# A recurrence with experts beside it, then attention with experts: routing steps put into the recurrence, expert down products turned, loads and small tables moved

### What is the reference?

```python
# layer 0: s is a recurrence over the 256 tokens of each of the 16 sequences
def step(carry, inp):
    h_ssm, h_rnn = carry
    bxt, dxt, gxt, iht = inp                      # products of x with input weights, made ahead
    h_ssm = silu(h_ssm @ A.T + bxt)               # width 64
    y_ssm = h_ssm @ Cw.T + Cb + dxt
    i_r, i_z, i_n = split(iht); h_r, h_z, h_n = split(h_rnn @ W_hh.T + b_hh)   # width 128 each
    r = sigmoid(i_r + h_r); z = sigmoid(i_z + h_z); n = tanh(i_n + r * h_n)
    h_rnn = (1 - z) * n + z * h_rnn
    return (h_ssm, h_rnn), gxt[:, :1] * y_ssm + gxt[:, 1:2] * (h_rnn @ proj_w.T + proj_b)
# layer 0: f is 8 experts (128 -> 512 -> 128, gelu), top 2 of a softmax, capacity 640 per expert and choice
rank = cumsum(one_hot(topi), axis=0); keep = (rank <= capacity) * one_hot(topi)
h = gelu(einsum('td,edf->etf', xt, W1) + b1); y = einsum('etf,efd->etd', h, W2) + b2
out = einsum('te,etd->td', w, y)
# layer 1: s is attention with 16 heads of 64, f is 160 experts (128 -> 64 -> 128, silu), top 8 of a sigmoid,
# and one shared expert
```

### What does the change do?

- The layer-0 routing is cut into pieces, and one or two of them run on VectorE after each of the first 16 recurrence steps. Its scratch moves out of the history buffer to `second`. Two of its products run inside steps 9 and 10. The scatter starts after step 16, and 56 plain steps stand before the units instead of 40, so 40 follow them instead of 56.
- In the expert units the down product holds the weights and moves the 256 hidden columns. Its transposed result gets its bias, is turned back by two transposes in the first step of the next unit, and is copied out after the second step of it.
- The steps of the units have no fillers.
- The rows gathered from the experts are weighed and added on VectorE, one tile after each of the last 32 steps, instead of on GpSimd.
- The bias of the projection and the rows for the layer-1 slots use products over 128 or 65 rows instead of one row; the slot offsets ride in the product over the tile totals.
- The constants of layer 1 are loaded earlier, in two groups; their preparation, two parts of the variance and a function table are moved ahead. The split of the attention weights goes to ScalarE and GpSimd. The table of expert tiles is made after the first sequence of attention instead of before it. The slots are handed over in four parts.
- The expert bias b2 of layer 0 is loaded as 8 columns instead of being copied to all partitions.

```diff
@@ -26,7 +26,8 @@
 SLOTS0 = 2 * CAP0 * E0
 UNITS0 = 2 * CAP0 // 256
 STEPS_MOE = UNITS0 * E0 * 4
-STEPS_BEFORE = 40
+STEPS_BEFORE = 56
+STEPS_ROUTING = 16
 STEPS_RESIDENT = 0
...
         hist_g = sb("hist_g", [P, B, T + 1])
         hist_s = sb("hist_s", [P, B, T + 1])
-        b2_sb = sb("b2_sb", [P, E0 * P])
+        b2_sb = sb("b2_sb", [P, E0])
+        slots0_yT = sb("slots0_yT", [P, 256])
+        b2_rest = sb("b2_rest", [P, E0 * P - E0 - 256])
         zeros = sb("zeros", [P, 1024])
...
@@ -379,23 +383,28 @@
             for k in range(2):
                 sp.wait_ge(scattered0[k], 16 * NT)
             load_unit(0)
-            sp.sem_inc(y0_stored, 16)
+            for _ in range(2):
+                sp.sem_inc(y0_stored, 16)
             with sp.Fori(0, UNITS0 * E0) as g:
                 sp.wait_ge(x0_turned, g + 1)
                 load_unit((g + 1) % (UNITS0 * E0))
-                sp.wait_ge(y0_out, g + 2)
+                sp.wait_ge(y0_out, g + 3)
                 sp.dma_start(ys0_dram[bass.ds(g * 256, 256), :].rearrange("(s p) d -> p s d", p=P),
                              slots0_y[:, :, :]).then_inc(y0_stored, 16)
 
+            sp.wait_ge(x0_in, 16 * (UNITS0 * E0 + 1))
+            sp.wait_ge(acc_final, NT)
+            for dst, src in ((rT, router), (rrow, router_row), (jcol[:, :], jcols), (sel_f, sel_w), (iota[:, :], iotas)):
+                sp.dma_start(dst, src).then_inc(consts_loaded, 16)
+            sp.wait_ge(y_ready, NG)
+            sp.wait_ge(zeroed, 16 * (SLOTS // 1024))
+            for dst, src in ((aw[:, :, :], attn_w.rearrange("p (k n) -> p k n", k=4)),
+                             (acols[:, :, :], attn_cols.rearrange("p (k n) -> p k n", k=2)),
+                             (sg_w[:, :], shared_gate), (sd_w[:, :], shared_down),
+                             (arows[:, :], attn_rows.partition_broadcast(P))):
+                sp.dma_start(dst, src).then_inc(attn_loaded, 16)
...
             pool.wait_ge(rnn_ready, STEPS_RESIDENT + 1)
             for n in range(NT):
                 if n >= 4:
-                    pool.wait_ge(rnn_ready, n * 6 // 5 - 2)
+                    pool.wait_ge(rnn_ready, STEPS_ROUTING + n * 6 // 5 - 2)
                 for k in range(2):
                     if n:
...
-                    .then_inc(acc_final, 1)
-
             for n in range(NT):
                 for k, dst in enumerate((xn_tok, second)):
                     if n:
@@ -513,11 +512,6 @@
                     nc.gpsimd.indirect_dma_start(dst[:, n, :], None, ys0_dram,
                                                  bass.IndirectOffsetOnAxis(ap=slot_from[:, n, k:k + 1], axis=0)) \
                         .then_inc(gathered0[k], 16)
-                if n:
-                    sum_rows(n - 1)
-            for k in range(2):
-                pool.wait_ge(gathered0[k], 16 * NT)
-            sum_rows(NT - 1)
 
             for g in range(NG):
                 tok = slice(512 * g, 512 * g + 512)
...
@@ -527,9 +521,13 @@
                 pool.wait_ge(gated, g + 1)
                 nc.gpsimd.tensor_tensor(x_all[:, tok], x_all[:, tok], sil[:, tok], ALU.add).then_inc(x1_ready, 1)
 
-            pool.wait_ge(slots_ready, 1)
+            w_qk = aw[:, 0:2, :].rearrange("p k n -> p (k n)")
+            pool.wait_ge(wq_scaled, 3)
+            nc.gpsimd.tensor_tensor(w_low[:, :], w_qk, w_qk_high[0].bitcast(F32), ALU.subtract).then_inc(w_split, 1)
+
             pool.wait_ge(zeroed, 16 * (SLOTS // 1024))
             for n in range(NT):
+                pool.wait_ge(slots_ready, n // 8 + 1)
                 for k in range(TOPK1):
                     if n and k % 2 == 0:
...
+                if g in (4, 6):
+                    square(1, squares, g // 2 - 2)
+            nc.scalar.activation(ln_std[:, 0:1], eps_col[:, :], ACT.Sqrt)
+            for c in range(2, 4):
                 square(1, squares, c)
             deviation(1)
-            act.wait_ge(attn_loaded, 16 * 10)
-
-            nc.scalar.mul(acols[:, 0, :], acols[:, 0, :], HD ** -0.5).then_inc(wq_scaled, 1)
-            nc.scalar.mul(aw[:, 0, :], aw[:, 0, :], HD ** -0.5).then_inc(wq_scaled, 1)
             nc.scalar.activation(top8[:, 0, 0:1], eps_col[:, :], ACT.Sigmoid)
             for g in range(NG):
                 act.wait_ge(turned, NG + g + 1)
@@ -669,6 +664,14 @@
             for n in range(NT):
                 act.wait_ge(probs1_mm, n + 1)
                 nc.scalar.activation(comb[:, n, :], ps_rec[n % 2][:, 0:E1], ACT.Sigmoid).then_inc(probs1_ready, 1)
+
+            act.wait_ge(attn_loaded, 16 * 5)
+            nc.scalar.mul(acols[:, 0, :], acols[:, 0, :], HD ** -0.5).then_inc(wq_scaled, 1)
+            nc.scalar.mul(aw[:, 0, :], aw[:, 0, :], HD ** -0.5).then_inc(wq_scaled, 1)
+            act.wait_ge(wq_scaled, 2)
+            nc.scalar.copy(w_qk_high[0], aw[:, 0:2, :].rearrange("p k n -> p (k n)")).then_inc(wq_scaled, 1)
...
-            pe.wait_ge(onehot_ready, 1)
-            nc.tensor.matmul(ps_rec[1][:, :], upper, scr[:, 1024:1536], start=True, stop=True).then_inc(ranks_ready, 1)
-            nc.tensor.matmul(ps_rec[0][:, :], ones, scr[:, 1024:1536], start=True, stop=True).then_inc(ranks_ready, 1)
+            def rank_sums(k):
+
+                pe.wait_ge(routed0, 2)
+                nc.tensor.matmul(ps_up[k][:, :], (ones, upper)[k], scr[:, 1024:1536], start=True, stop=True) \
+                    .then_inc(ranks_ready, 1)
+
...
-                keep_warm(4 if early is None else 1)
+                keep_warm(fillers)
...
+                    pe.wait_ge(y0T_ready, g + 1)
+                nc.tensor.matmul(ps_y[:, 0, 0:256], w2_sb[:, wbuf, j, :], h_sb[:, j % 2, :],
+                                 start=(j == 0), stop=(j == 3)).then_inc(down_done, 1)
+
+            def turn_y(g):
+
+                pe.wait_ge(y0T_ready, g + 1)
+                pe.wait_ge(y0_out, g + 1)
                 for s in range(2):
-                    last = nc.tensor.matmul(ps_y[:, 0, P * s:P * s + P], h_sb[:, j % 2, P * s:P * s + P],
-                                            w2_sb[:, wbuf, j, :], start=(j == 0 and s == 0), stop=(j == 3),
-                                            skip_group_check=True)
-                last.then_inc(down_done, 1)
+                    last = nc.tensor.transpose(ps_y[:, 1, P * s:P * s + P], slots0_yT[:, P * s:P * s + P], ident)
+                last.then_inc(y0_turned, 1)
 
             def unit(g, ep, wbuf):
                 def last_early():
                     down(g, ep, wbuf, 2)
                     turn_rows(g + 1)
 
+                def first_late():
+                    up(g, ep, wbuf, 1)
+                    turn_y(g)
+
                 t = STEPS_BEFORE + g * 4
-                step(t, lambda: up(g, ep, wbuf, 0), lambda: up(g, ep, wbuf, 1))
-                step(t + 1, lambda: up(g, ep, wbuf, 2), lambda: down(g, ep, wbuf, 0))
-                step(t + 2, lambda: up(g, ep, wbuf, 3), lambda: down(g, ep, wbuf, 1))
-                step(t + 3, last_early, lambda: down(g, ep, wbuf, 3))
-
-
-            pe.wait_ge(slots0_ready, 1)
+                step(t, lambda: up(g, ep, wbuf, 0), first_late, 0)
+                step(t + 1, lambda: up(g, ep, wbuf, 2), lambda: down(g, ep, wbuf, 0), 0)
+                step(t + 2, lambda: up(g, ep, wbuf, 3), lambda: down(g, ep, wbuf, 1), 0)
+                step(t + 3, last_early, lambda: down(g, ep, wbuf, 3), 0)
+
+
...
-            with pe.Fori(0, STEPS_BEFORE // 4) as u:
+            for t in range(9):
+                step(t)
+            step(9, lambda: rank_sums(0), fillers=1)
+            step(10, lambda: rank_sums(1), fillers=1)
+            for t in range(11, STEPS_ROUTING):
+                step(t)
+            with pe.Fori(STEPS_ROUTING // 4, STEPS_BEFORE // 4) as u:
                 for j in range(4):
                     step(u * 4 + j)
             turn_rows(0)
@@ -926,6 +947,8 @@
                 for half in range(2):
                     with pe.Fori(0, UNITS0) as i:
                         unit((ep * 2 + half) * UNITS0 + i, ep, half)
+            turn_y(UNITS0 * E0)
+            pe.wait_ge(y0_out, UNITS0 * E0 + 2)
             with pe.Fori((STEPS_BEFORE + STEPS_MOE) // 4, T // 4) as u:
...
                 last.then_inc(y_ready, 1)
 
 
             for g in range(NG):
                 turn(g, 1)
-            pe.wait_ge(attn_loaded, 16 * 10)
+            pe.wait_ge(consts_loaded, 16 * 12)
             pe.wait_ge(bias_split, 1)
             for n in range(NT):
                 pe.wait_ge(xnT_ready, NG + n // 4 + 1)
@@ -975,10 +998,7 @@
                 dst = (ps_rec[n % 2])[:, 0:E1]
                 if n >= 2:
                     pe.wait_ge(place_read, n - 1)
-                nc.tensor.matmul(dst, ones[0:1, :], offs[0:1, :], start=True, stop=False)
-                if n:
-                    nc.tensor.matmul(dst, upper_b[0:NT, n - 1:n].to_broadcast([NT, P]), tile_tot,
-                                     start=False, stop=False)
...
```

(204 more changed lines are left out.)

150 lines of the change are left out of this document (56 added, 94 removed).

### What does the profiler show before the change?

The page is one execution under the profiler, slowest core; times in us unless marked ns, Lnnn a source line. Parts: engine busy times, 40 slices in busy tenths (PEclk is TensorE's granted clock), DMA queues, the critical chain, the costliest instruction groups (busy, mean ns, idle before and its releaser), DMA issues.

```text
span 2061.6 us, 47914 instructions
## 1 busy us (share of the span) xinstructions
PE 1775.4 (86%) x13377; PEld 1473.1 (71%) x13378; DVE 1201.3 (58%) x4522; ACT 979.1 (47%) x3031; POOL 719.9 (35%) x774
## 2 busy tenths in 40 slices
PE   4599999999999997578888888899997887878777
PEld 2266899999997776446666666699996665666656
DVE  4534445454545555656676767656663666666666
ACT  2211344444442223306666666655553656565656
POOL 0155000000006874015656665500002455555552
PEclk9789999999999999759999999999999899898999
DMA  9711011111101110401111111176663111111110
GB/s 344 280 36 38 26 36 36 36 36 36 38 28 28 31 25 1 161 8 42 43 65 41 66 42 66 57 208 196 198 198 102 33 43 39 41 41 42 42 42 26
DMA packets 154506, 149.30 MB, mean 72 GB/s; under 512 B 17043, under 2 KB 134486, under 8 KB 154198
## 3 DMA queue, kind: packets, MB, share of 16 engines
q1 hardware_dynamic: 131828, 100.99, 15.2%
q0 software_dynamic: 21760, 46.18, 7.8%
q10 hardware_dynamic: 866, 1.52, 0.2%
HBM read 70.95 MB, written 77.66 MB: 72 GB/s over the span
## 4 chain that ended last, share of the span: by engine, by line
PE 74%; another core or an unknown queue 7%; DVE 6%; issue 6%; ACT 4%; DMA 1%; DVEq 0%; ACTq 0%; SPq 0%; POOL 0%; POOLq 0%
PE ps_t L1052 7%; PE ps_y L837 6%; PE ps_y L1031 5%; PE ps_rec L988 5%; PE ps_y L895 4%; PE ps_up L886 4%; PE ps_up L1018 4%; PE ps_up L1117 4%; PE ps_t L1134 4%; PE ps_rec L850 3%; PE ps_rec L852 3%; PE ps_rec L1009 3%; PE ps_t L855 3%; PE ps_t L853 3%
## 5 line engine op out<-in xcount | busy, mean ns | idle before, releaser
L550 POOL DMA_INDIRECT rows_g<-ys_dram,slot x256 | 252.7, 987 | 445.6 <-DMA ys_dram<-slots_y 238.9
L538 POOL DMA_INDIRECT xs_dram<-xn_tok,slot x256 | 250.7, 979 | 263.5 <-DVE slot L1501 96.1
L1617 DVE TENSOR_REDUCE negmax<-ps_up 128x2 f32<-128x512 f32 x256 | 166.4, 687 | 156.8 <-remote 87.9
L719 ACT ACTIVATE probs<-ps_up,negmax 128x256 f32<-128x256 f32 x512 | 237.0, 484 | 0.5 <-DVE negmax L1617 0.5
L837 PE MATMUL ps_y<-zeros 128*128 128x512 bf16 x752 | 222.3, 385 | 0.0
L1379 DVE SCALAR_TENSOR_TENSOR mixn<-ps_rec,cols_sb,th_r 128x16 f32<-128x16 f32 x256 | 59.9, 234 | 259.0 <-ACT th_r L608 127.2
L696 ACT COPY probsT<-ps_y 128x512 f32<-128x512 f32 x256 | 150.4, 588 | 125.3 <-PE ps_y L1031 71.7
L1052 PE MATMUL ps_t<-probsT,v_sb 128*64 128x256 f32 x1024 | 158.1, 432 | 39.6 <-ACT probsT L696 23.9
L1009 PE MATMUL ps_rec<-aw,xb 128*128 128x128 f32 x520 | 96.6, 313 | 99.7 <-ACT rsumsT L711 71.1
L1031 PE MATMUL ps_y<-misc,probs 128*128 128x128 f32 x1024 | 169.6, 291 | 1.8 <-ACT probs L719 1.8
L1031 PEld LDWEIGHTS ps_y<-misc,probs 128*128 128x128 f32 x1024 | 119.5, 147 | 60.0 <-ACT probs L719 54.1
(11 more groups left out here) (245 smaller groups left out, 4618.3 us busy)
## 6 DMA issues: line engine op xcount, KB each, us to landing
xs_dram<-zeros SPq DMA_DIRECT2D x52, 512.0 KB, 5.5
xn_tok<-xs_dram SPq DMA_DIRECT2D x88, 256.0 KB, 2.9
ys_dram<-slots_y SPq DMA_DIRECT2D x84, 256.0 KB, 2.4
slots_x<-xs_dram SPq DMA_DIRECT2D x41, 128.0 KB, 2.1
ys_dram<-slots_y SPq DMA_DIRECT2D x40, 128.0 KB, 1.8
gate<-w_gate SPq DMA_DIRECT2D x1, 5120.0 KB, 19.5
down<-w_down SPq DMA_DIRECT2D x8, 640.0 KB
w_sb<-w POOLq DMA_DIRECT2D x16, 256.0 KB, 4.9
```

The costliest lines, as they stand in the source:

```text
L538: nc.gpsimd.indirect_dma_start(xs_dram, bass.IndirectOffsetOnAxis(ap=slot[:, n, k:k + 1], axis=0), xn_tok[:, n, :], None).then_inc(scatter ...
L550: nc.gpsimd.indirect_dma_start(rows_g[:, i % 16, :], None, ys_dram, bass.IndirectOffsetOnAxis(ap=slot[:, i // TOPK1, i % TOPK1:i % TOPK1 + ...
L719: nc.scalar.activation(probs[:, a, i, :], ps_s[a][:, T * i:T * i + T], ACT.Exp, bias=negmax[:, a, i:i + 1], accum_out=sums[:, j % 4, i, a: ...
L1617: V.tensor_reduce(negmax[:, a, :], ps_s[a][:, :].rearrange("p (i t) -> p i t", i=2), AX_X, ALU.max, negate=True).then_inc(max_ready, 1)
```

### What were the times without the change?

| stretch of the span, us | what runs | TensorE busy, us | VectorE busy, us | granted clock |
|---|---|---|---|---|
| 76 to 107 | layer-0 routing | 12.05 | 18.37 | 0.61 |
| 107 to 213 | recurrence with the scatter | 97.98 | 40.50 | 0.87, then 1.00 |
| 315 to 420 | recurrence with expert units | 104.67 | 51.78 | 1.00 |
| 660 to 700 | recurrence with the gather | 38.34 | 20.85 | 1.00 |
| 780 to 820 | joining the parts of layer 0 | 33.26 | 21.24 | 0.97 |
| 820 to 850 | second norm, loads of constants | 6.97 | 13.48 | 0.53 |
| 850 to 918 | layer-1 routing | 58.01 | 44.64 | 0.69 |

### Did it help?

Change in run time: +10.7%.

The changed kernel took 2359.89 us (median of 10 runs, 2270.85 to 2377.12) against 2060.18 us before (2054.86 to 2072.07). The ratio is 1.107, with an interval of 1.101 to 1.114. The changed kernel's runs lie unusually far apart: this ratio compares fast runs with fast runs, here 2270.85 and 2294.96 us, while the medians give 1.145, and the profiled execution, with 2370.7 us, is one of the slow ones.

What follows compares the result with a forecast made beforehand. Through layer 0 the recurrence chain over TensorE, ScalarE and VectorE, and single-engine stretches around it, were taken as the bound. 24 + 16 + 4 + 9 + 16 + 12 + 5 = 86 us, plus 2: predicted 1968 us, 1942 to 1994.

Steps and rivals of the forecast that it cites:

- the clock should hold: In the expert units, TensorE stays nearly full without fillers, so the granted clock should hold; 16 us of gain counted there.
- The strongest way to be slower: Without fillers the clock halves in 400 us of units, each 2.5 us step grows 0.7: 110 us added, about 2085; slower 0.02.
- the 0.65 that were counted: Expert units: four fillers go and one turn comes in, 0.65 us per unit, at most 26 us over 40 units.
- The turned down product saves nothing: Expert units: no gain from turning the down product, since up and down products are equally busy in the kernel before.
- Sums on VectorE: Last recurrence steps: taking the sums off GpSimd removes stretched VectorE operations, 4 us of gain.
- Routing inside the recurrence: Recurrence waits 25.77 us for routing; most cut pieces fit VectorE's gaps, last ones overrun some 4 us; 24 us gain.
- the multi-row bias product: Where the parts are joined, ScalarE waits 17.0 us for one-row products; VectorE then limits, so 9 us of gain.
- the earlier constants: Loading constants earlier removes a 12.3 us wait and the bias work behind it, 16 us of gain.
- the slot loop: In the slot loop VectorE waits 19.9 us for TensorE, of which 12 us go.
- the moved tables: Moving tile table and weight split frees 5.27 us and about 4 before it; attention gives back 4: 5 us gain.
- the 17.0 us for which ScalarE waited on products: ScalarE's wait for one-row products while the parts are joined; its removal was counted as 9 us, VectorE then limiting.

### Why was the prediction wrong?

**The main cause.** The forecast was 1968 us (1942 to 1994), faster with 0.97; the kernel took 2359.89 us. The change takes the fillers (products on zeros whose results nobody reads) out of the 160 recurrence steps that carry expert products. In the second unit of four such steps the granted clock falls from 1.00 (2.4 GHz) to 0.50 (1.2 GHz) and stays there for 700 us, and a step takes 4.5 us instead of 2.5. With one filler put back in each of these steps and nothing else undone, the clock stayed at 1.00 in them and the kernel took 2074.25 us: by the medians the missing fillers cost 286 us, against the two shortest times of the changed kernel (2270.85 and 2294.96 us) about 209 us. The kernel before with only these fillers left out took 2357.41 us against 2064.33 us, 293 us more, so they cost about as much without any of the rest.

**The step that failed.** The prediction said that TensorE stays nearly full without the fillers, so that the clock should hold, and counted 16 us of gain. It took the profile's busy time for what keeps the clock. That was no ground: in the kernel before, the stretch from 315 to 420 us has TensorE busy for 104.67 us at a clock of 1.00, and with nothing but the fillers of the units left out for 105.00 us at 0.50, with 446 instructions done instead of 816. At half clock the same products take longer, so the engine reads as full either way. The trace of the kernel before already had such a stretch, near the start of the recurrence, shortly before the clock rose (its length, busy us of TensorE, its weight loads, VectorE, ScalarE and GpSimd, granted clock, DMA share, GB/s):

```profile
118.00:124.00 6.00, 6.00 (x24) 4.35 (x23) 1.11 (x8) 0.49 (x3) 2.88 (x3) 0.50 0.06 22
```

The Trainium skill says in "TensorE: Matmul & The Clock Gate", Part 1, that "the default state is throttled, and activity releases the throttle". The trace agrees that the low clock is what is left when the fillers go. Gaps in which TensorE idles, which the same Part 1 of the Trainium skill warns of, would not have been a sign here: TensorE was busy for 105.00 of 105 us at 0.50. Which property of the fillers keeps the clock up no run shows.

**The risk that was named and priced too low.** The strongest way to be slower was told rightly, the clock at half in the units, but at 0.02 and with 0.7 us per step. The prediction gives no working for the 0.7 us. In a step of a unit TensorE is full, and its work is what the step lasts: 2.50 us less 0.21 for the filler is some 2.3 us at the full clock, an estimate, and twice that is 4.6 us at half. The measured step at half clock is 4.48 us (17.92 us a unit), so the price is 2.0 us per step and not 0.7: the units took 301 us more in the profiled execution and not 110. The chance of 0.02 had no more behind it than the busy time.

**What leaving the fillers out brings while the clock holds** was summed about rightly, but it lasts for one unit. The first unit of the changed kernel, still at 1.00, took 9.74 us against 10.28 us for the first unit before: 0.54 us of the 0.65 that were counted.

**The turned down product saves nothing**, as the prediction said: with fillers in both, the kernel with the turned product took 2074.25 us and the one with the old product 2061.24 us, and their unit steps differ by 0.16 us per unit, some 6 of these 13 us, for the two transposes and the second copy that the turned form needs. It moves the same 256 columns. Where the other 7 us come from was not asked.

**Sums on VectorE: the second miss.** The prediction counted 4 us of gain from taking the sums of the gathered rows off GpSimd. The last 39 steps took 167.8 us instead of 101.7, 66 us of loss. The sums themselves are harmless on VectorE. But on GpSimd they had stood between the gathers, a pair every 4.2 us; without them a pair follows every 2.8 us, and TensorE's results come late while that lasts, with steps of up to 20 us. With the gathers put back to back in the kernel before and its sums left on GpSimd, 16 steps took 109.7 us instead of 43.0 and the whole 2170.15 us against 2100.1 us. With the fillers back, the sums on VectorE and each pair of gathers held to 1.2 steps, which made it one pair every 3.3 us, the 39 steps took 106.0 us and the whole 2046.54 us against 2100.1 us: a ratio of 0.975, where the forecast stood at 0.956. The step that failed here is that the sum had no term for what closer gathers do to the rest: an engine off the chain was taken to be free to run faster.

**Routing inside the recurrence: right.** 24 us were counted. The first step closes at 80.97 us instead of 107.08, and step 56 closes 23.1 us earlier in all. The parts differ from what was said: the 16 steps behind the first are 9.8 us shorter too, and from there to step 56, with the scatter still to do, 12.8 us are given back. On the other chip the same point comes 33.0 us earlier (255.0 us in the kernel with fillers and paced gathers, 288.0 in the kernel before with only its gathers unpaced), so the gain is shown, but not to a few us.

**From the last step to the attention: right, a little too small.** 9 + 16 + 12 + 5 = 42 us were counted for the multi-row bias product, the earlier constants, the slot loop and the moved tables; it is 50.3 us (151.4 to 101.1). Up to the turning of the normed rows 24.3 us came of 25 counted, though the 17.0 us for which ScalarE waited on products are still 15.9; from the counting of the chosen experts to the attention 25.8 us came of 17. The 5 us for the moved tables had 4 us in them that the attention would give back. The part from the attention to the end is 13.4 us longer in the profile after and 9 us in the kernels with fillers. No run takes these terms apart.

**What stays open.** How closely spaced indirect gathers hold up TensorE's products was not found; only that they do, and that one pair every 3.3 us instead of 2.8 ends it. That the products themselves run late, and not only their signals, is inferred. The Trainium skill, in "TensorE: Matmul & The Clock Gate", Part 1, warns that the gate's trace events have been unreliable and that the gate has been seen stuck at a quarter for over 50 us; no run here shows the true clock of the products in question. A quarter would not account for them either: results that follow every 0.43 us at half clock would follow every 0.9 us (an estimate), and they came 2.1 us apart. Why the changed kernel's runs lie between 2271 and 2377 us was not traced either. Their mean clocks go with it, from 0.834 to 0.79, which is what more or fewer steps at half clock would give, so the one trace behind the 700 us and 301 us above stands for the longer of these runs.

### What carries over to other kernels?

Products that only keep TensorE going are worth as much as the clock that they hold: before taking them out, ask what is left in that stage, and do not take the profile's busy share for an answer, since it read 100% at either clock here. When work is moved off an engine that issues indirect transfers, the work may have been the pause between them that kept the rest fast: look at how closely they will follow each other, and if need be pace them by the stage that they run beside.

### What did the runs show of the hardware?

- In the kernel before without the fillers of its units, a loop whose products are mostly 16 columns wide, the granted clock fell to 0.50 and stayed there for 669 us, with TensorE busy for 105.00 of 105 us; with one product of 512 bf16 columns per step of 2.5 us it was 1.00, with TensorE busy for 104.67 us.
- An expert product in few instructions with many moved columns costs TensorE the same as in twice as many with half the columns: in the kernel before, over the same 400 us, 106.9 us for 315 instructions of 256 columns and 107.8 us for 624 of 128, though the second form loads weights twice as often.
- Beside indirect gathers of 128 rows, one every 1.4 us, the results of TensorE's 16-column products came 2.1 us apart, where they are listed 0.43 us apart at half clock, at 48 GB/s and 18% of the DMA engines over the stretch from 680 to 740 us. Beside one pair every 4.2 us or every 3.3 us the steps kept their 2.5 to 2.7 us.
